# Feed-forward attention scores of two examples together in two row tiles, with ScalarE's and VectorE's order by kind of step

## The diff under test

The scores of examples b and b+1 are made in one step, every second step, in the step that has no mixing products. The first two experts' products contract over 64 rows only, rows 0 to 63 into the one bank and rows 64 to 127 into the other; for the third expert the queries and keys are now stored with even examples in rows 0 to 63 and odd ones in rows 64 to 127, so that its two products are those of the two examples. A bank thus holds one expert for both examples and the third expert of one of them. ScalarE's evictions of the third expert become four of 64 rows and two examples instead of two of four examples; a clearing on GpSimd falls away. VectorE takes the maxima of both banks in the step of the scores, and after the variance. ScalarE evicts the values and the probabilities ahead of the exponentials in a step with scores, and behind the exponentials and the mask copies of both banks in the other.

```diff
     q0 = [sb(f"f_q0{i}", [HD, G, S + 2]) for i in range(2)]
-    k2 = [sb(f"f_k2{i}", [128, G, S]) for i in range(2)]
+    k2 = [sb(f"f_k2{i}", [128, G // 2, S]) for i in range(2)]
...
-    qk2 = [sb(f"f_qk2{i}", [128, G, S]) for i in range(2)]
+    q2 = [sb(f"f_q2{i}", [128, G // 2, S]) for i in range(2)]
...
                     last = nc.tensor.transpose(B_ZT[:, n * S:(n + 1) * S], z[(j - ZT) % 2][:, n * 64:n * 64 + 128],
                                                ident[0:S, 0:S])
                 last.then_inc(p["zT"], 1)
+        def step1(t, j, i):
             b = t - SC
-            if there(b, BATCH):
+            if (j - SC) % 2 == 0 and there(b, BATCH):
                 u, s = (j - SC) % 8 // 4, (j - SC) % 4
-                first = isinstance(b, int) and b < 2
                 if opening(b):
                     pe.wait_ge(att_d["cbd"], BATCH)
                     pe.wait_ge(att_d["off"], NG)
                 if s == 0:
                     pe.wait_ge(a["tile"], 3 * groups(i, j, SC) + 3)
                     pe.wait_ge(d["conv"], 3 * groups(i, j, SC) + 3)
-                if first:
-                    if b == 1:
-                        pe.wait_ge(att_d["rn"], BATCH // 2)
-                    nc.tensor.matmul(B_S[b][0:S, 0:NE * S], identb[0:S, 0:S], causalb[:, :, :].rearrange("p e s -> p (e s)"),
-                                     start=True, stop=False, skip_group_check=True)
+                if isinstance(b, int) and b < 2:
+                    pe.wait_ge(att_d["rn"], BATCH // 2)
+                    for x in B_S:
+                        nc.tensor.matmul(x[0:S, 0:NE * S], identb[0:S, 0:S], causalb[:, :, :].rearrange("p e s -> p (e s)"),
+                                         start=True, stop=False, skip_group_check=True)
                 else:
-                    pe.wait_ge(a["mask"], b - 1)
-                for e, (ql, kr) in enumerate([(q0c[u], k01[u]), (q1[u], k01[u]), (qk2[u], k2[u])]):
-                    last = nc.tensor.matmul(B_S[(j - SC) % 2][0:S, e * S:(e + 1) * S], ql[:, s, :], kr[:, s, :], start=False, stop=(e == NE - 1),
-                                            skip_group_check=True)
+                    pe.wait_ge(a["mask"], b)
+
+                for n, x, operands in ((0, s, ((q0c, k01), (q1, k01))), (1, s + 1, ((q0c, k01), (q1, k01))),
+                                       (2, s // 2, ((q2, k2), (q2, k2)))):
+                    for w, (q, k) in enumerate(operands):
+                        rows = slice(HD * w, HD * (w + 1))
+                        last = nc.tensor.matmul(B_S[w][0:S, n * S:(n + 1) * S], q[u][rows, x, :], k[u][rows, x, :],
+                                                start=False, stop=(n == 2), skip_group_check=True)
                 last.then_inc(p["score"], 1)
-        def step1(t, j, i):
             b = t - MX
             if (j - MX) % 2 and there(b, BATCH):
                 if isinstance(b, int) and b == 1:
...
         return step, step1, step2
 
     def scalar(act):
+        def values(t, j, i):
+            b = t - VS
+            if there(b, BATCH):
+                u, s = (j - VS) % 8 // 4, (j - VS) % 4
+                act.wait_ge(p["v"], b + 1)
+                nc.scalar.activation(value(j - VS)[0:S, :], B_V[0:S, 0:DIM], ACT.Copy).then_inc(a["v"], 1)
+                nc.scalar.activation(hid[u][:, s, 0:NH], B_V[0:S, DIM:DIM + NH], ACT.Relu).then_inc(a["hid"], 1)
+
+        def turned(t, j, i):
+            b = t - PT
+            if there(b, BATCH):
+                act.wait_ge(p["probT"], b + 1)
+                nc.scalar.activation(probT[(j - PT) % 2][:, :, :], B_PT[0:SP, 0:NE * S].rearrange("p (e s) -> p e s", e=NE),
+                                     ACT.Copy).then_inc(a["probT"], 1)
+
         def step(t, j, i):
             b = t - ZT
             if there(b, BATCH):
...
                 elif n == 1:
                     nc.scalar.activation(k01[u][:, :, :], src, ACT.Identity, bias=f_bqk[:, 1:2]).then_inc(a["tile"], 1)
                 else:
-                    nc.scalar.activation(qk2[u][:, :, :], src, ACT.Identity, bias=f_bqs[:, 2:3], scale=SCALE)
-                    if isinstance(c, int) and c < 2:
-                        act.wait_ge(g["low"], c + 1)
-                    nc.scalar.activation(k2[u][0:HD, :, :], src[HD:128], ACT.Identity, bias=f_bqk[HD:128, 2:3])\
-                        .then_inc(a["tile"], 1)
+                    for odd, rows in ((0, slice(0, HD)), (1, slice(HD, 128))):
+                        nc.scalar.activation(q2[u][rows, :, :], src[0:HD, odd::2], ACT.Identity, bias=f_bqs[0:HD, 2:3], scale=SCALE)
+                        last = nc.scalar.activation(k2[u][rows, :, :], src[HD:128, odd::2], ACT.Identity, bias=f_bqk[HD:128, 2:3])
+                    last.then_inc(a["tile"], 1)
             b = t - MX
             if (j - MX) % 2 and there(b, BATCH):
                 act.wait_ge(p["mix"], pairs(i, j, MX) + 1)
...
             if (j - LG - 2) % 4 == 0 and there(b, BATCH):
                 act.wait_ge(g["shift"], groups(i, j, LG + 2) + 1)
                 nc.scalar.activation(gexp[:, :, :], gexp[:, :, :], ACT.Exp).then_inc(a["gexp"], 1)
+            if (j - SC) % 2 == 0:
+                values(t, j, i)
+                turned(t, j, i)
             b = t - SC
             if there(b, BATCH):
                 u = (j - SC) % 2
-                act.wait_ge(d["nmax"], b + 1)
-                for e in range(NE):
-                    last = nc.scalar.activation(prob[u][:, e, 0:S], B_S[u][0:S, e * S:(e + 1) * S], ACT.Exp, bias=nmax[u][:, e:e + 1],
+                if u == 0:
+                    act.wait_ge(d["nmax"], b + 2)
+                for e, (w, n) in enumerate(((0, u), (1, u), (u, 2))):
+                    last = nc.scalar.activation(prob[u][:, e, 0:S], B_S[w][0:S, n * S:(n + 1) * S], ACT.Exp, bias=nmax[w][:, n:n + 1],
                                                 accum_out=prob[u][:, e, S:SP])
                 last.then_inc(a["exp"], 1)
-            b = t - VS
-            if there(b, BATCH):
-                u, s = (j - VS) % 8 // 4, (j - VS) % 4
-                act.wait_ge(p["v"], b + 1)
-                nc.scalar.activation(value(j - VS)[0:S, :], B_V[0:S, 0:DIM], ACT.Copy).then_inc(a["v"], 1)
-                nc.scalar.activation(hid[u][:, s, 0:NH], B_V[0:S, DIM:DIM + NH], ACT.Relu).then_inc(a["hid"], 1)
-            b = t - PT
-            if there(b, BATCH):
-                act.wait_ge(p["probT"], b + 1)
-                nc.scalar.activation(probT[(j - PT) % 2][:, :, :], B_PT[0:SP, 0:NE * S].rearrange("p (e s) -> p e s", e=NE),
-                                     ACT.Copy).then_inc(a["probT"], 1)
+            b = t - SC
+            if (j - SC) % 2 and there(b, BATCH - 1):
+                act.wait_ge(a["exp"], b + 1)
+                for x in B_S:
+                    nc.scalar.activation(x[0:S, 0:NE * S], causalb[:, :, :].rearrange("p e s -> p (e s)"), ACT.Copy)\
+                        .then_inc(a["mask"], 1)
+            if (j - SC) % 2:
+                values(t, j, i)
+            if (j - SC) % 2:
+                turned(t, j, i)
             b = t - LG
             if (j - LG) % 4 == 0 and there(b, BATCH):
                 act.wait_ge(d["lsub"], groups(i, j, LG) + 1)
                 nc.scalar.activation(lexp[:, :, :], lexp[:, :, :], ACT.Exp).then_inc(a["lexp"], 1)
-            b = t - SC
-            if there(b, BATCH) and there(b + 2, BATCH):
-                act.wait_ge(a["exp"], b + 1)
-                nc.scalar.activation(B_S[(j - SC) % 2][0:S, 0:NE * S], causalb[:, :, :].rearrange("p e s -> p (e s)"),
-                                     ACT.Copy).then_inc(a["mask"], 1)
         return step
 
     def vector(dve):
...
         def step1(t, j, i):
             m, n, r, o, u = t - PT, t - ZT, t - SC, t - OA, j % 2
             um, un, ur = (j - PT) % 2, (j - ZT) % 8 // 4, (j - SC) % 2
-            if there(r, BATCH):
-                dve.wait_ge(p["score"], r + 1)
-                nc.vector.reduce_max(nmax[ur][:, :], B_S[ur][0:S, 0:NE * S].rearrange("p (e s) -> p e s", e=NE), AX, negate=True)\
-                    .then_inc(d["nmax"], 1)
             if there(t, BATCH):
                 dve.wait_ge(d["aggr"], t + 1)
                 nc.vector.tensor_scalar(vare[u][:, :], mv[u][:, 1:2], LN_EPS, None, ALU.add).then_inc(d["var"], 1)
+            if (j - SC) % 2 == 0 and there(r, BATCH):
+                dve.wait_ge(p["score"], pairs(i, j, SC) + 1)
+                for w in range(2):
+                    nc.vector.reduce_max(nmax[w][:, :], B_S[w][0:S, 0:NE * S].rearrange("p (n s) -> p n s", n=NE), AX, negate=True)\
+                        .then_inc(d["nmax"], 1)
             if there(n, BATCH):
                 s = (j - ZT) % 4
                 dve.wait_ge(a["zT"], n + 1)
...
                 nc.gpsimd.memset(x[:, :, 0:1], 0.0).then_inc(g["edge"], 1)
                 nc.gpsimd.memset(x[:, :, S + 1:S + 2], 0.0).then_inc(g["edge"], 1)
```

(8 more changed lines are left out.)

## The program it belongs to

```
h = tok(x)
h = h + attn(layernorm(h))
x = layernorm(h)
gate = softmax(relu(x @ Wg1 + bg1) @ Wg2 + bg2);  w_e = softmax of the top 2
qk = x @ Wqk + bqk;  q, k = three experts of 64 features each
for e in range(3):
    if e == 0: q_0 = conv3(q_0) + conv_b        # over time, per feature
    att = q_e @ k_e.T / sqrt(64), causal mask
    y_e = softmax(att) @ (x @ Wv[e] + bv[e])
h = h + concat(w_e * y_e) @ Wp + bp
```

## Baseline

| | before |
|---|---|
| median of 3 runs | 623.02 us (621.5 to 624.65) |
| profiled execution | 623.15 us, span 621.4 us |
| TensorE (PE) busy in the span | 573.5 us (92%) |
| VectorE (DVE) busy | 509.9 us (82%) |
| ScalarE (ACT) busy | 508.1 us (82%) |
| GpSimd (POOL) busy | 326.2 us (53%) |
| chain that ended last, share of PE | 64% |

### Profiler output for the unedited kernel

How to read it: one execution, slowest core, us unless ns; L and a number is a source line. 1 busy time by engine, 2 the same in 40 slices (tenths; PEclk the granted TensorE clock), 3 DMA queues, 4 the chain that set the end, 5 groups by cost and what they waited for, 6 DMA issues and landing times.

```text
span 621.4 us, 18542 instructions
## 1 busy us (share of the span) xinstructions
PE 573.5 (92%) x5359; PEld 461.7 (74%) x5359; DVE 509.9 (82%) x1618; ACT 508.1 (82%) x1547; POOL 326.2 (53%) x561
## 2 busy tenths in 40 slices
PE   5998679799999999999999989999999999999985
PEld 2654334577777777777777878888888888888874
DVE  1689878899899999998977788888888888888663
ACT  2889735888888888888889569889888888888883
POOL 2336874877677777777779343333333333333220
PEclk9999856999999999999999999999999999999999
DMA  4530000111111111111111000000000000000011
GB/s 122 122 81 17 5 2 1 14 15 16 14 13 13 13 13 13 13 14 13 13 15 15 12 0 14 26 27 26 28 25 25 23 22 25 25 25 26 26 32 39
DMA packets 71230, 15.24 MB, mean 25 GB/s; under 512 B 61535, under 2 KB 70884, under 8 KB 71176
## 3 DMA queue, kind: packets, MB, share of 16 engines
q1 hardware_dynamic: 70618, 14.49, 11.3%
q10 hardware_dynamic: 558, 0.14, 0.1%
HBM read 5.21 MB, written 6.14 MB: 18 GB/s over the span
## 4 chain that ended last, share of the span: by engine, by line
PE 64%; DVE 8%; ACT 8%; issue 4%; DMA 1%; POOL 1%; SPq 0%; ACTq 0%; DVEq 0%; POOLq 0%
PE bank L989 8%; PE bank L1386 8%; PE bank L1359 5%; PE bank L1331 5%; PE bank L873 5%; PE bank L977 4%; PE bank L1372 4%; PE bank L1400 3%; PE bank L881 3%; PE bank L1401 3%; PE bank L1346 3%; PE bank L933 2%; PE bank L888 2%; PE bank L1310 2%; ACT sq L1046 2%
## 5 line engine op out<-in xcount | busy, mean ns | idle before, releaser
L1187 POOL TENSOR_TENSOR kl<-kf,kh 125x768 f16<-125x768 f32 x64 | 105.2, 1643 | 9.4 <-POOL kh L1181 0.3
L1005 ACT ACTIVATE kf<-bank,ln 125x384 f32<-125x384 f32 x128 | 74.5, 583 | 22.3 <-PE bank L881 22.3
L1181 POOL CAST kh<-kf 125x768 f16<-125x768 f32 x64 | 52.8, 824 | 38.9 <-ACT kf L1005 23.3
L1449 ACT ACTIVATE f_prob<-bank,f_nmax 125x125 f32<-125x125 f32 x192 | 67.5, 362 | 4.6 <-DVE f_nmax L1532 3.9
L1660 POOL TENSOR_TENSOR f_rstd<-f_vare,neg_half 125x1 f32<-125x1 f32 x64 | 37.3, 583 | 64.2 <-DVE f_vare L1536 63.6
L1062 DVE TENSOR_REDUCE mx_all<-bank 125x384 f32 (+1 forms) x128 | 67.5, 549 | 3.7 <-PE bank L873 2.0
L989 PE MATMUL bank<-w_vo,rnT 84*125 84x192 f32 x256 | 58.0, 349 | 10.0 <-ACT rnT L1050 8.5
L1062 DVE TENSOR_REDUCE mxk<-bank 125x6 f32<-125x384 f32 x128 | 65.0, 548 | 1.0 <-PE bank L873 0.8
L989 PEld LDWEIGHTS bank<-w_vo,rnT 84*125 84x125 f32 x256 | 39.6, 187 | 22.8 <-ACT sq L1046 13.3
L873 PE MATMUL bank<-w_q,ysT_all 84*125 84x384 bf16 x128 | 45.0, 357 | 2.5 <-DVE mxk L1062 1.6
L1500 DVE TENSOR_TENSOR h_all<-bank,h_all 125x192 f32 (+1 forms) x64 | 22.7, 354 | 27.9 <-PE bank L1401 27.7
(11 more groups left out here) (244 smaller groups left out, 2107.3 us busy)
## 6 DMA issues: line engine op xcount, KB each, us to landing
out<-h_all SPq DMA_DIRECT2D x64, 93.8 KB
xg<-in_x SPq DMA_DIRECT2D x16, 195.3 KB
cbd<-csqz SPq DMA_DIRECT2D x128, 24.0 KB, 1.9
f_w<-in_f_w SPq DMA_DIRECT2D x1, 304.0 KB
f_w<-in_f_w SPq DMA_DIRECT2D x2, 152.0 KB
wqk_a<-in_wq SPq DMA_DIRECT2D x1, 144.0 KB
wqk_a<-in_wk SPq DMA_DIRECT2D x1, 144.0 KB
wv_a<-in_wv SPq DMA_DIRECT2D x1, 144.0 KB
```

What stands on the lines that cost most here:

```text
L1005: nc.scalar.activation(kf[u % 2][:, half * HALF:(half + 1) * HALF], B_X[half][0:S, 0:HALF], ACT.Exp, bias=ln4[0:S, :]).then_inc(a["ek"], 1)
L1181: nc.gpsimd.tensor_copy(kh[(j - KQ) % 2][0:S, :], kf[(j - KQ) % 2][:, :]).then_inc(g["kh"], 1)
L1187: nc.gpsimd.tensor_tensor(kl[(j - KQ) % 2][0:S, :], kf[(j - KQ) % 2][:, :], kh[(j - KQ) % 2][0:S, :], ALU.subtract).then_inc(g["kl"], 1)
L1449: last = nc.scalar.activation(prob[u][:, e, 0:S], B_S[u][0:S, e * S:(e + 1) * S], ACT.Exp, bias=nmax[u][:, e:e + 1], accum_out=prob[u][:, ...
```

## Forecast, written ahead of the run

The prediction took TensorE to bound the feed-forward. Of 32 x 0.66 = 21 us off its path, a third to a half would be lost to waits, leaving 13 us: 610 us, range 602 to 621.

## On the chip

New time over old: 1.0384, so slower.

The changed kernel takes 647.24 us (645.56 to 649.21) against 623.74 us for the kernel before. The ratio is 1.0384, with a 95% interval of 1.0341 to 1.0426: 3.8% slower, where 610 us had been forecast.

A forecast was written before the change was run, and what follows sets the result against it.

The forecast's parts named there:

- That TensorE set the pace: Feed-forward alone: TensorE sets the pace, busy 253.66 of 260 us, with the chain almost only through its instructions.
- That two half-row products issue together: Scores on TensorE: twelve issues for a pair, in six couples on different rows and banks, each couple issuing together.
- That this saves 0.66 us a pair: Scores on TensorE: a pair costs about 0.66 us instead of 1.32 us, 21 us off TensorE's path over 32 pairs.
- that a third to a half of the saving is all that waits can take: Feed-forward: waits lose a third to a half of the 21 us, and 13 us remain.
- That two maxima in one step push VectorE's work later by 0.5 us: VectorE's step with scores: normalized rows that the next transpose needs come about 0.5 us later.
- That both masks hang closely with the scores: Ahead of a pair's products: both masks must be in, tying exponentials, masks and next scores more tightly; no size of its own.
- That the shorter period would use up ScalarE's waits for TensorE: Feed-forward: ScalarE's waits for TensorE, 14.8 + 7.8 us, about 0.7 us for a pair, would be used up.
- The slower case that the forecast named, 629 us: TensorE's scores: row halves don't issue together, waiting for both masks costs some 0.2 us a pair; slower had chance 0.11.

## Afterwards

### Why the prediction was wrong

**The main cause.** In the changed kernel TensorE stands about 0.86 us for each pair ahead of the mixing products, until VectorE has added the last output product out of the bank that they are to write. (The trace has its weight loads idle there for 26.3 us over 25 pairs, 0.3 us in all before; about 0.2 us of each gap would be there without a wait.) In the kernel before, the 0.66 us of scores stood between the transposes and the mixing products, and VectorE made its addition behind them. The change moves these scores into the other step. With only that position changed in the kernel before, the mixing products ahead of the scores, it took 640.85 us instead of 622.44 us: 18 us more. In the steady part some three quarters of this stand ahead of the mixing products; the rest, as far as the waits tell, comes with the scores' later place in that step. In the changed kernel VectorE's longer step with two maxima adds to the stall.

**That TensorE set the pace: right, for the kernel before.** It was busy 253.66 of 260 us, and the chain ran from one of its instructions to the next.

**That two half-row products issue together: right. That this saves 0.66 us a pair: a second step that failed, too large.** Weight loads of the scores in the kernel after, with the one ahead and the one behind them:

```profile
412.99 0.14 PEld L1310 LDWEIGHTS bank<-ident,f_z 125*128 125x128 f32 x1
413.30 0.18 PEld L1335 LDWEIGHTS bank<-f_k,f_q0c 64*125 64x125 f32 x1 [0.16 <-issue]
413.31 0.18 PEld L1335 LDWEIGHTS bank<-f_k,f_q 64*125 64x125 f32 x1
413.40 0.18 PEld L1335 LDWEIGHTS bank<-f_k,f_q0c 64*125 64x125 f32 x1
...
414.15 0.18 PEld L1362 LDWEIGHTS bank<-f_wh,f_zTh 128*125 128x125 f32 x1
```

Couples start together, 0.01 us apart, every 0.1 us. But six of them take 0.85 us from the first load to the values' load, not 0.64, and the first starts 0.2 us later behind the transposes than a full-row load did, with 0.16 us of idle time: going to half rows and back costs time. The Trainium skill, TensorEngine Tiling (Array Packing), section Key Properties, says that changing the tiling mode drains TensorE; the trace agrees, with these gaps. From the transposes' first load to the values' first load a step with scores takes TensorE 1.32 us on average, between 380 and 580 us, where it took 0.92 us. So the pair saves 0.66 - 0.40 = 0.26 us, 8 us over 32 pairs instead of 21. No run has the couples without the move, so this share is read from the trace alone.

**The step that failed: that a third to a half of the saving is all that waits can take.** The estimate looked at who waits, and for how long, in the kernel before, and counted the scores' removal from the mixing step as pure gain. It didn't ask what those scores covered. The addition ended at 487.23 us, 0.36 us before the scores did, so hardly any wait showed. But without the scores the mixing products would have been up 0.66 us earlier, 0.30 us ahead of that end. With the position alone changed, the steps with mixing products grew by 0.41 us; in the changed kernel, with VectorE's longer step, the stall is 0.86 us, more than the 0.26 us saved. The difference, 0.60 us, is most of the 0.71 us that the pair grew by in the steady part; the other 0.11 us stand at other places of the step with scores, the output product above all (0.91 us from its first load to the next transposes, 0.82 us before).

**That two maxima in one step push VectorE's work later by 0.5 us: right in size, wrong in the place where it counts.** It was seen only for the normalized rows of the next transposes, whose wait grew from 1.8 to 3.0 us in all. What it delays first is the addition. From one addition to the next in a step with scores, VectorE took 4.74 us (404.33 to 409.07 us; 0.5 us of it is the collision told below) and, a pair later, 4.29 us (413.30 to 417.59 us) where the kernel before took 3.63 us (483.24 to 486.87 us). With one maximum cut to 8 columns the kernel took 638.62 us instead of 647.24 us, so this step is on the path.

**That both masks hang closely with the scores: not seen in the changed kernel.** Ahead of each block of scores TensorE is idle for the same 0.16 us, so it does not wait for the masks. They come forward only when the addition's wait is eased: with the values ahead of the mixing products, the scores' loads stand idle ahead of 17 blocks for 9.8 us.

**That the shorter period would use up ScalarE's waits for TensorE: it did not come to that.** The period grew, and the two waits took 18.5 and 3.1 us where they took 14.8 and 7.8 us.

**The slower case that the forecast named, 629 us, had the wrong mechanism.** It needed half rows that don't issue together, and they do, and a wait for the masks of 0.2 us a pair, which is not there.

**Why easing one wait gives little back.** With VectorE's addition first and the values ahead of the mixing products the kernel still took 638.25 us: the mixing products' wait was gone but for 3.6 us, and the transposes of the probabilities waited for VectorE's probability product instead. With both maxima nearly taken away as well, it took 632.42 us, still 1.4% above the kernel before. In the old mixing step the scores also lay between one output product and the next transposes of probabilities, so they gave cover to that hand-off too. That this, and ScalarE's chain of exponentials and masks behind it, share out the last 9 us is argued from the waits, and not separated by a run.

**The last steps.** Of the 24.5 us of span, 8 lie in the last fifteen steps. What the lower clock there costs is not settled. The kernel with ScalarE's old order in the step with scores, at full clock, took 51.5 us for these steps against 55.0 us, which gives an estimate of 3.5 us; but the changed kernel's execution with the highest mean clock of four, 0.971, was its slowest (649.21 us).

### What to carry to other kernels

Before work is taken off the engine that sets the pace, look at what that work covered: ask for each wait that follows it in program order when its releaser ended, and how much slack is left without it. Where a bank is handed between two engines, the slack of that hand-off can be worth more than the work saved: here 0.86 us of stall for 0.26 us saved. Work that is added to the other engine ahead of the same hand-off comes on top. Expect that easing one hand-off of a tight loop brings the next one forward.

### What the runs showed of the hardware beyond expectation

**A VectorE product is held up by a GpSimd product.** In the changed kernel GpSimd's gate product meets VectorE's probability product. The gate product waits for ScalarE's eviction of the values, which stands behind the exponentials and both masks in every second step; that this is what brings the two together is argued. From the timelines of the kernel after, VectorE and GpSimd:

```profile
404.95 1.05 DVE L1527 TENSOR_TENSOR f_prob<-f_prob,f_mixw 125x378 f32<-125x378 f32 x1
```

```profile
404.62 0.96 POOL L1615 TENSOR_TENSOR f_gprod<-f_hid,f_wg 125x396 f32<-125x396 f32 x1 [2.15 <-ACT f_hid L1414]
```

Every fourth probability product of the kernel after (15 of 64) meets the gate product and takes 1.05 us, twice near the end 1.3 us; the others, and all of the kernel before, take about 0.54 us. The end of the one shown, 406.00 us, is 0.42 us after the gate product's, 405.58 us, so it seems to be held until then. With the gate product made to wait for the probability product, none of the 64 took more than 0.56 us. The Trainium skill, SBUF — State Buffer, section Who interferes with whom, says that a VectorE instruction with two SBUF inputs contends with a GpSimd instruction that reads SBUF; the trace agrees.

**The clock fell in the last steps.** Busy times of the kernel after by stretch; the third figure from the end is the granted clock:

```profile
605.00:615.00 10.00, 8.40 (x69) 6.82 (x67) 7.15 (x20) 8.96 (x32) 1.47 (x2) 1.00 0.10 30
615.00:625.00 10.00, 7.79 (x40) 6.10 (x40) 5.19 (x21) 5.38 (x25) 2.63 (x11) 0.54 0.07 20
625.00:630.00 5.00, 4.77 (x28) 3.79 (x30) 1.73 (x6) 2.82 (x10) 0.00 (x0) 0.50 0.07 21
```

TensorE was busy 8.40 of the 10 us before it fell from 2.4 to 1.2 GHz, and it stood idle for 1.0 us from 612.6 us and for 1.4 us from 614.9 us. The kernel before ran its last steps at full clock, and so did most of the others. In two it fell too: with the values made ahead of the mixing products (0.54 from 610 to 615 us, behind an idle stretch of 2.5 us from 607.0 us), and with the gate product made to wait (0.66 from 615 to 620 us, behind one of 2.1 us from 612.7 us). What sets it off is not shown.
